# Text tokens' attention scores: contraction over a head pair's 32 channels, two pairs in different rows of the array

## The edit

In the ninth chunk the fp32 product of a pair takes only the pair's own 32 rows of `kl_bd` and `qk_xt`, in place of all 128. The two bf16 products of a group of two pairs are issued first, then the two fp32 products. The other chunks are as they were.

```diff
                     o = ps[:, 2 + pp % 2, 0:w]
                     r = half_rows(p % 2)
                     ins = pe.matmul(o, g1[r, half_cols(p)], coef_t[r, 512 * k:512 * k + w], start=True, stop=not text)
-                    if text:
-                        ins = pe.matmul(o, kl_bd[:, g, 2 * pp:2 * pp + 2, :].rearrange("p h j -> p (h j)"),
-                                        qk_xt[:, g, :], start=False, stop=True)
-                    ins.then_inc(S["s1_pe"], 1)
+                    if not text:
+                        ins.then_inc(S["s1_pe"], 1)
+                if text:
+
+                    for pp in pps:
+                        r = slice(32 * pp, 32 * pp + 32)
+                        pe.matmul(ps[:, 2 + pp % 2, 0:w], kl_bd[r, g, 2 * pp:2 * pp + 2, :].rearrange("p h j -> p (h j)"),
+                                  qk_xt[r, g, :], start=False, stop=True).then_inc(S["s1_pe"], 1)
```

## The program it belongs to

```python
q_l = q.reshape(b, h, m, l, dh).mean(axis=3)
k_l = k.reshape(b, h, m, l, dh).mean(axis=3)
sim1 = jnp.einsum('bhid,bhjd->bhij', q, k_l)
attn1 = jax.nn.softmax(sim1, axis=-1)
out = attn1 @ (attn2_inv @ (attn3 @ v))
```

## The kernel as it stood

| | |
|---|---|
| median of 3 runs | 1108.85 us (1104.54 to 1110.79) |
| profiled execution | 1109.32 us, span 1107.2 us |
| PE busy | 938.7 us (85%) |
| DVE busy | 703.5 us (64%) |
| ACT busy | 516.4 us (47%) |
| chain that ended last | PE 59%, DVE 28%, ACT 4% |

### Profiler output for the unedited kernel

How to read it: one execution, slowest core, us unless ns; L and a number is a source line. 1 busy time by engine, 2 the same in 40 slices (tenths; PEclk the granted TensorE clock), 3 DMA queues, 4 the chain that set the end, 5 groups by cost and what they waited for, 6 DMA issues and landing times.

```text
span 1107.2 us, 23286 instructions
## 1 busy us (share of the span) xinstructions
PE 938.7 (85%) x10044; PEld 512.0 (46%) x10044; DVE 703.5 (64%) x1106; ACT 516.4 (47%) x905; POOL 250.1 (23%) x349
## 2 busy tenths in 40 slices
PE   2478798999887888899778879999999978897998
PEld 1246443344564533345555334455666645532345
DVE  7868634687696446886965358862332287637984
ACT  1033564465435554554355635544433324564553
POOL 6628100000082000000630002712545240001320
PEclk9588998899988989999889989999999979998999
DMA  9000000001300000111120002324756330001332
GB/s 344 1 8 2 2 1 1 19 40 58 102 7 1 2 1 1 60 56 63 64 97 3 1 1 86 134 105 134 230 192 222 136 111 3 2 1 39 124 134 81
DMA packets 27919, 73.89 MB, mean 67 GB/s; under 512 B 5285, under 2 KB 6569, under 8 KB 27690
## 3 DMA queue, kind: packets, MB, share of 16 engines
q1 hardware_dynamic: 19754, 48.29, 12.0%
q0 software_dynamic: 8064, 24.13, 6.7%
HBM read 36.22 MB, written 36.18 MB: 65 GB/s over the span
## 4 chain that ended last, share of the span: by engine, by line
PE 59%; DVE 28%; issue 6%; ACT 4%; DMA 2%; POOL 0%; SPq 0%; DVEq 0%; ACTq 0%
PE ps L1805 8%; PE ps L1975 7%; DVE m3part L1198 6%; DVE arena L1277 5%; PE ps L1792 5%; PE ps L2114 4%; PE ps L1955 4%; PE ps L2130 4%; PE ps L1959 3%; PE ps L1755 3%; PE ps L1906 3%; PE ps L1748 2%; ACT prob L857 2%; DVE r_all L1301 2%; PE ps L1938 2%
## 5 line engine op out<-in xcount | busy, mean ns | idle before, releaser
L1277 DVE TENSOR_REDUCE arena<-ps 128x16 bf16<-128x1024 f32 x132 | 161.1, 1220 | 104.5 <-PE ps L1906 94.7
L1198 DVE TENSOR_REDUCE m3part<-ps 128x2 f32<-128x1024 f32 x128 | 154.2, 1220 | 54.9 <-PE ps L1748 54.8
L904 ACT ACTIVATE prob<-ps 128x512 f32<-128x512 f32 (+1 forms) x288 | 147.8, 559 | 58.6 <-PE ps L1938 53.0
L1805 PE MATMUL ps<-arena 64*64 64x64 f32 x3840 | 137.8, 229 | 7.0 <-DVE arena L1244 3.7
L1805 PEld LDWEIGHTS ps<-arena 64*64 64x64 f32 x3840 | 127.0, 143 | 30.2 <-issue 13.5
L866 ACT ACTIVATE arena<-ps 128x512 f32<-128x512 f32 x96 | 57.4, 597 | 106.7 <-PE ps L1805 106.7
L496 POOL TENSOR_TENSOR arena<-arena 128x512 f32<-128x512 f32 x3 | 3.8, 1265 | 408.4 <-ACT arena L778 408.4
L843 ACT ACTIVATE prob<-ps 128x512 f32<-128x512 f32 x128 | 69.4, 595 | 47.8 <-PE ps L1755 47.8
L980 ACT ACTIVATE prob<-ps 128x512 f32<-128x512 f32 x96 | 52.0, 595 | 80.4 <-PE ps L2114 80.4
L1748 PE MATMUL ps<-coef_t,g 64*128 64x512 bf16 x256 | 52.2, 424 | 37.6 <-DVE m3part L1198 33.4
L917 ACT ACTIVATE out_sb<-ps 128x512 f32<-128x512 f32 x64 | 38.2, 597 | 94.0 <-PE ps L1975 94.0
(11 more groups left out here) (298 smaller groups left out, 1490.2 us busy)
## 6 DMA issues: line engine op xcount, KB each, us to landing
out<-out_sb SPq DMA_DIRECT2D x32, 512.0 KB, 2.6
rows_dram<-o_even SPq DMA_DIRECT2D x12, 512.0 KB, 8.3
y_dram<-prob SPq DMA_DIRECT2D x12, 512.0 KB, 3.2
arena<-out SPq DMA_DIRECT2D x6, 512.0 KB, 5.8
ql_bd<-rows_dram SPq DMA_DIRECT2D x6, 512.0 KB, 5.2
kl_bd<-rows_dram SPq DMA_DIRECT2D x6, 512.0 KB, 5.1
arena<-out SPq DMA_DIRECT2D x8, 256.0 KB, 3.0
out<-arena SPq DMA_DIRECT2D x8, 256.0 KB, 2.0
```

Source lines behind the costliest of these rows:

```text
L904: act.activation(p1[:, g, pp, 0:w], ps[:, 2 + pp % 2, 0:w], ACT.Exp).then_inc(S["p1_ready"], 1)
L1198: ins = dve.tensor_reduce(m3part[:, p:p + 2, u % CH], ps[:, bank:bank + 2, :], AX.X, ALU.max)
L1277: dve.tensor_reduce(halves[:, :, MAXROW:MAXROW + 8], ps[:, 0:2, :].rearrange("p a (h c) -> p a h c", c=LM), AX.X, ALU.max).then_inc(S["s1m ...
L1805: ins = pe.matmul(pinv_bank(i)[r, n, :], lhs[r, n, :], rhs[r, n, :], start=True, stop=True)
```

## On the chip

Run time went down by 0.75%.

The changed kernel took 1100.29 us (median of 7 runs, 1092.77 to 1104.22) beside 1108.22 us for the kernel before (median of 7, 1104.54 to 1110.79): a ratio of 0.9925, with a 95% interval of 0.990 to 0.995, which by the ratio is 8.3 us less (5.5 to 11.1); the two medians lie 7.9 us apart.

A forecast was written before the change was run, and what follows sets the result against it. TensorE was taken to bound the text chunk: 0.50 us saved in each of 16 groups gives 8.0 us, less 0.5 us for waits, so 7.5 us and a forecast of 1101.3 us, range 1097.0 to 1106.5 us.

The forecast's parts named there:

- That TensorE bounds the chunk, and all four chunks count: Text chunk of each batch: waits go from product to product on TensorE; all four chunks are on the chain.
- That fp32 products in different rows run at once: Score groups in the text chunk: two fp32 products in different rows overlap, taking 0.42 to 0.55 us, say 0.48.
- That the bf16 two run at once: Score groups in the text chunk: the two bf16 products, one behind the other in different rows, take 0.18 us together.
- That different rows are what does it: Score groups: columns moved stay the same, products stand behind each other in different rows; group 0.66 us, not 1.16.
- The strongest way to the other side: Narrow 32-row tiles don't run at once, height changes empty the array: 0.2 us more per group, kernel 1112 us.
- The deductions: 0.5 us off in all: first pair's score ready later, and ScalarE needs its exponentials in turn before the bank is free.

## Looking back

### Why the prediction was right, and where a step of it was off

**The cause.** The changed kernel is 8.3 us faster because TensorE bounds the text chunk and a group of two pairs (two bf16 and two fp32 products) costs it 0.58 us of the chain in place of 1.15. Two things make that up, each shown by a run. The new order alone, with all 128 rows, took the group to 0.80 us and the kernel to 1102.0 us beside 1108.1: the two bf16 products, now next to each other in different halves of the rows, take 0.16 us in place of 0.32, and the two fp32 ones, now back to back, 0.64 in place of 0.84. Putting the two fp32 products in different rows on top of it took these from 0.64 to 0.42 us and the group to 0.58; the changed kernel, run again beside it, took 1099.8 us. The rows alone, in the old order, left the group at 1.14 us and the kernel at 1107.9.

**That TensorE bounds the chunk, and all four chunks count: right.** The chain went through its products one after the other before and goes through them after. From first to last fp32 score record the four text chunks lost 2.1, 2.1, 2.2 and 2.1 us.

**That fp32 products in different rows run at once: right, and more fully than I took it.** I estimated the two at 0.48 us, between 0.42 for fully at once and 0.55. They took 0.42, the time of one. My working was the ratio of 0.65 from four expert-layer products of 256 columns, times 0.84 us for two fp32 products in turn. The ratio came from a duration, which holds the overlap with the next line; in the chain of the kernel before the same four take 1.06 us:

```profile
841.21 1.06 PE ps L2114 x8
```

That is 0.61 of 1.74, and would still give 0.51 us. The larger error was the 0.84: it is what two cost with a bf16 product of another height ahead of each, while back to back they cost 0.64, and 0.42 is 0.66 of that. With both products in the same 32 rows the two took 0.64 us, so it is the different rows, not the smaller number (that kernel, which leaves out half of the text part, took 1106.4 us, where 0.22 us more in each of 16 groups would make about 1103; the difference lies outside the text chunks and stays open). The Trainium skill, "TensorE: Matmul & The Clock Gate", section "Why this matters for your kernels", says that one product over 32 rows takes as long as one over 128 and that the gain is that tiles run side by side; this trace agrees, with 321 ns for one record against 326, and 0.42 us for two in different rows against 0.64 in the same.

**That the bf16 two run at once: right.** I took 0.18 us for the two; the chain has 0.16.

**That different rows are what does it: incomplete.** This step missed a condition. I gave the whole gain to the different rows and the order no price of its own, though 0.20 of the 0.57 us come from the two fp32 products standing back to back, which needs no different rows. And without the order the rows brought nothing (1.14 us a group, ratio 1.000), while products of one tile height, 64 rows each, in the very same old order took 0.45 us a group and 10.8 us off a kernel that leaves out half of the text part. So what held the old order back is the change of tile height (the rows that a product takes of the array) at every product: two products of 32 rows ran side by side, and so did two of 64, but not one of each, even in different rows. Before, a group had three such changes inside it (64, 128, 64, 128 rows); after, it has one (64, 64, 32, 32). What one change costs is read in two places: 0.14 us between the bf16 and the fp32 products (0.58 us with it, 0.44 without, in the same order; the fp32 weight loads start 0.16 us behind the bf16 ones with it and 0.01 us without), and 0.10 us where the projection's full-array product follows one of fewer rows (0.21 against 0.11 us). The dearest of the three was the middle one, which kept the second pair from running beside the first: one pair alone took 0.16 + 0.42 = 0.58 us, and now two take that. The Trainium skill, "TensorEngine Tiling (Array Packing)", section "Key Properties", says that "Mode switching requires drain". The trace agrees, with those 0.14 and 0.10 us and the missing overlap.

**The strongest way to the other side: half true.** I feared that changing between tile heights empties the array, 0.2 us more for each group and 1112 us. A change of height does cost time and overlap, but the kernel before paid for it already, three times in each group, and the change takes two of the three away and adds one, behind half of the groups. The other half of the fear, that loading 32-row tiles keeps them from running at once, fell with the 0.42 us for two.

**The deductions: too small, and from the wrong source.** I took 0.5 us off for waits on ScalarE. They are nearly absent: in the profiled execution one group, in the last batch, has its bf16 two at 0.24 us in place of 0.16, and ScalarE's own wait for the fp32 product fell from 5.2 to 1.0 us. What was really given back is at the projection: behind 8 of the 16 groups the next product on the full array costs 0.21 us instead of 0.11. So the sum is 16 x 0.57 = 9.1 us, less 8 x 0.10 = 0.8, less 0.08 for the one wait: 8.2 us, where I had 8.0 less 0.5. The gain per group was 0.07 us too small, 1.1 us in all, and the deduction 0.4 us too small, so the two errors cancelled in part; that was luck. The predicted 1101.3 us stood 1.0 us above the measured 1100.3, and 0.6 us of that come from the time before, which was 1108.9 us in the first runs and 1108.2 in all seven.

### What to carry to other kernels

Count the changes of tile height in a run of short products before counting the products. Put products of one height behind each other, in different rows: two then take the time of one, while fewer rows alone save nothing. (The two also stood in different PSUM banks here, which no run varied.) Take the cost of a product from the chain of waits and not from its duration in the timeline, which holds the overlap with its neighbours.

### What the runs showed that was not expected

Interleaving by itself costs nothing: bf16, fp32, bf16, fp32 at 64 rows each took 0.45 us, and bf16, bf16, fp32, fp32 took 0.44. Only with a change of height did the same order cost 1.14 us.

Two fp32 products one behind the other on the full array cost less than two apart: 0.64 us together, where each alone between bf16 products cost 0.42, so 0.84.

Executions of one and the same program differ early on. Up to the text chunk's scores all programs here are alike, and the first fp32 score product started between 265.8 and 272.4 us. In the eight profiles it started at 265.8, 266.4 and 269.4 us where the granted clock from 100 to 200 us was 0.97, at 268.9 where it was 0.95, and between 270.2 and 272.4 where it was 0.91 to 0.93. So the spans of two profiles, 16.5 us apart here, say little of a change of 8 us, and its stage has to be read by itself.
